# Splitting the attention row maxima before their transpose in a two-layer cross-attention network

**Trace summary.** One profiled execution on the slowest core, in us unless ns is written; L12 is line 12 of the kernel. 1 busy time (PEld: TensorE's weight loads), 2 busy tenths in 40 slices (PEclk: granted clock), 3 DMA queues, 4 the chain that ended last, 5 costly groups with the idle time before them and its releaser, 6 DMA issues.

```text
span 640.3 us, 10086 instructions
## 1 busy us (share of the span) xinstructions
PE 486.1 (76%) x3635; PEld 329.0 (51%) x3635; DVE 371.6 (58%) x872; ACT 316.5 (49%) x642; POOL 78.5 (12%) x115
## 2 busy tenths in 40 slices
PE   0766984995998887897279998568768269379898
PEld 0433352663656675785132554235556245167797
DVE  7778645655835452334799772267673893465322
ACT  1210580670494735622522778669883507476311
POOL 5460000000001020002195000000001000001000
PEclk9987696896999997998765999857898758679899
DMA  2376062077003020002000000000000000000000
GB/s 61 86 170 141 1 151 53 18 187 168 5 25 62 19 51 20 0 1 78 1 0 3 3 3 3 1 8 5 5 7 4 0 3 8 4 5 2 0 22 21
DMA packets 33545, 22.52 MB, mean 35 GB/s; under 512 B 2696, under 2 KB 33176, under 8 KB 33496
## 3 DMA queue, kind: packets, MB, share of 16 engines
q1 hardware_dynamic: 33368, 21.88, 14.5%
q0 software_dynamic: 128, 0.00, 0.0%
HBM read 14.45 MB, written 6.31 MB: 32 GB/s over the span
## 4 chain that ended last, share of the span: by engine, by line
PE 47%; DVE 26%; DMA 10%; ACT 7%; issue 6%; SPq 4%; POOL 0%; DVEq 0%; ACTq 0%; POOLq 0%
DVE mx L1317 11%; PE bank L916 7%; PE bank L1014 5%; PE bank L1015 5%; PE bank L959 4%; PE bank L952 4%; PE bank L1026 4%; ACT E L1113 3%; DMA Q<-q_parts 3%; PE bank L845 3%; DMA q_parts<-k_rg 3%; PE bank L922 2%; DMA k_parts<-k_rg 2%; PE bank L897 2%; PE bank L846 2%
## 5 line engine op out<-in xcount | busy, mean ns | idle before, releaser
L1113 ACT ACTIVATE E<-bank,qs 128x512 f32<-128x512 f32 x200 | 120.7, 712 | 63.1 <-PE bank L916 35.3
L1317 DVE TENSOR_REDUCE mx<-bank 128x2 f32<-128x512 f32 (+1 forms) x200 | 121.5, 676 | 31.1 <-PE bank L897 31.1
L1113 ACT ACTIVATE E<-bank 128x512 f32<-128x512 f32 x100 | 53.0, 601 | 51.9 <-PE bank L916 33.9
L622 POOL TENSOR_SCALAR ve<-mv 128x2 f32<-128x2 f32 x24 | 5.9, 245 | 484.9 <-DVE mv L1189 484.9
L897 PE MATMUL bank<-v_rg,Q 96*128 96x256 bf16 (+1 forms) x320 | 41.0, 287 | 27.8 <-DVE Q L1288 20.8
L916 PE MATMUL bank<-Q,v_rg 96*128 96x256 bf16 x320 | 52.0, 315 | 6.8 <-DMA Q<-mr 6.3
L1352 DVE TENSOR_SCALAR kx_rg<-E 128x512 bf16<-128x512 f32 x100 | 41.1, 423 | 19.5 <-ACT E L1113 15.1
L1014 PE MATMUL bank<-hA,F1A 128*128 128x256 f32 x160 | 49.2, 389 | 0.0
L897 PE MATMUL bank<-k_rg,Q 96*128 96x256 bf16 x160 | 31.3, 342 | 22.5 <-DMA Q<-q_parts 17.9
L1015 PE MATMUL bank<-hB,F1B 96*128 96x256 f32 x160 | 48.2, 382 | 0.0
L897 PEld LDWEIGHTS bank<-v_rg,Q 96*128 96x128 bf16 x320 | 24.1, 120 | 43.7 <-issue 22.7
(11 more groups left out here) (184 smaller groups left out, 879.9 us busy)
## 6 DMA issues: line engine op xcount, KB each, us to landing
Q<-q_parts SPq DMA_DIRECT2D x24, 240.0 KB
k_parts<-k_rg SPq DMA_DIRECT2D x15, 240.0 KB, 3.4
k_rg<-k_parts SPq DMA_DIRECT2D x12, 240.0 KB
q_parts<-k_rg SPq DMA_DIRECT2D x8, 240.0 KB, 3.8
Q<-mr SPq DMA_DIRECT2D x72, 10.0 KB
kx_rg<-k_parts SPq DMA_DIRECT2D x3, 240.0 KB
x<-in_x SPq DMA_DIRECT2D x1, 640.0 KB, 4.2
F1A<-in_L_xattn_ff_w SPq DMA_DIRECT2D x1, 640.0 KB, 6.5
```

What stands on the lines that cost most here:

```text
L1113: A(E[:, i % RING, :], p[:, :], ACT.Exp, scale=SCALE if a < 2 else qs[:, 8:9]).then_inc(*done)
L1317: V.tensor_reduce(mx[:, n % 2, per * u:per * u + per], bank(stage, key)[:, :].rearrange("p (f w) -> p f w", w=w), X, ALU.max, negate=True) ...
```

**Starting point.**

- time, three runs: 639.98, 643.04, 648.57 us; median 643.04 us
- profiled execution, span: 640.3 us
- PE busy: 486.1 us (76%)
- VectorE (DVE) busy: 371.6 us (58%)
- ScalarE (ACT) busy: 316.5 us (49%)
- GpSimd (POOL) busy: 78.5 us (12%)
- chain that ended last: PE 47%, DVE 26%, DMA 10%, ACT 7%, issue 6%, SyncE's queue 4%
- mean granted TensorE clock: 0.848

**Computes.**

```python
def attention(x, ctx, Wq, Wk, Wv, Wo, bo, heads):      # layer 1; layer 0 is the same without fq_*
    q = fq_sym(x @ Wq); k = fq_sym(ctx @ Wk); v = fq_sym(ctx @ Wv)
    ...                                                  # heads apart
    scores = jnp.einsum('bhnd,bhmd->bhnm', q, k) * dh ** (-0.5)
    w = jax.nn.softmax(scores, axis=-1)
    w = fq_zero(w)                                       # delta = max(w) / 255, over the whole tensor
    out = jnp.einsum('bhnm,bhmd->bhnd', w, v)
    return out.transpose(0, 2, 1, 3).reshape(b, n, c) @ Wo + bo
h = attention(layer_norm(x, ...), layer_norm(x, ...), Wq1, Wk1, Wv1, Wo1, bo1, heads); x = x + h
h = attention(layer_norm(x, ...), ctx, Wq2, Wk2, Wv2, Wo2, bo2, heads);               x = x + h
x = x + geglu_ff(layer_norm(x, ...), W1, b1, W2, b2)
```

**Patch.** VectorE now splits the maxima in `mx` as they lie (128 x 40, from SBUF) into `mxp`, three parts beside each other for each half of the tokens. TensorE multiplies each half, 128 x 60 bf16, with a bf16 identity, which gives the transposed parts on 60 partitions. ScalarE copies them from PSUM to `mr` as bf16, and SyncE sends from there, 20 partitions for each part. VectorE makes the bf16 identity at the start. `lrow` keeps its operations; its waits are counted apart. The plan of tasks is the same.

```diff
--- before.py
+++ after.py
@@ -440,6 +440,7 @@
                              "ctxk": lambda k: int(k < 2)})
     max_no = counts(plan, {"maxrow": 1})
     row_no = counts(plan, {"maxrow": 1, "lrow": 1})
+    lrow_no = counts(plan, {"lrow": 1})
     round_no = counts(plan, {"round": 1})
     mask_no = {e: counts(plan, {"mask": lambda k, e=e: int(e in mask_shares(k))}) for e in ("vector", "scalar", "pool")}
     gelu_no = counts(plan, {"gelu": lambda k: int(not by_chunk(*k)), "gate": lambda k: int(by_chunk(*k[:2]))})
@@ -492,7 +493,10 @@
         selS = sb("selS", [128, G, 32])
         selX = sb("selX", [128, G, 64])
         mx = sb("mx", [128, 2, 2 * H])
-        mr = sb("mr", [H, 2, 3, N], BF16)
+        mxr = sb("mxr", [128, 2, H])
+        mxp = sb("mxp", [128, 2, 2, 3, H], BF16)
+        identb = sb("identb", [128, 128], BF16)
+        mr = sb("mr", [3 * H, 2, 3, N], BF16)
         mres = sb("mres", [H, N])
         st = sb("st", [128, NT, 6])
         mv = sb("mv", [128, NT, 2])
@@ -562,6 +566,7 @@
         round_in = sem("round_in")
         mask_in = {e: sem(f"mask_{e}") for e in ("vector", "scalar", "pool")}
         mr_in = sem("mr_in")
+        split_in = sem("split_in")
         rows_in = [sem("rows_in0"), sem("rows_in1")]
         wmax_v, ln_in = sem("wmax_v"), sem("ln_in")
         gelus, gated = sem("gelus"), sem("gated")
@@ -793,9 +798,12 @@
                     a, b = key
                     n = row_no[stage, key]
                     r = first_row(a) + (3 if stage == "lrow" else 0)
-                    sp.wait_ge(mr_in, n + 1)
+                    if stage == "maxrow":
+                        drained(sp, stage, key)
+                    else:
+                        sp.wait_ge(mr_in, lrow_no[stage, key] + 1)
                     for i in range(3):
-                        sp.dma_start(Q[r + i:r + i + 1, :, b * N:b * N + N], mr[:, n % 2, i, :]
+                        sp.dma_start(Q[r + i:r + i + 1, :, b * N:b * N + N], mr[H * i:H * i + H, n % 2, 0, :] if stage == "maxrow" else mr[0:H, n % 2, i, :]
                                      ).then_inc(rows_in[n % 2], 16)
                 elif stage == "down" and key == (0, B - 1):
                     filled(sp, stage, key)
@@ -898,10 +906,12 @@
                     last.then_inc(bank_full, 1)
                 elif stage == "maxrow":
                     a, b = key
-                    drained(pe, "score", (a, b, UNITS[a % 2] - 1))
+                    n = max_no[stage, key]
+                    pe.wait_ge(split_in, n + 1)
                     for k in range(2):
-                        last = turn(p[0:H, 128 * k:128 * k + 128], mx[:, max_no[stage, key] % 2, H * k:H * k + H],
-                                    ident[:, :])
+                        last = mm(p[0:3 * H, 128 * k:128 * k + 128],
+                                  mxp[:, n % 2, k, :, :].rearrange("p i h -> p (i h)"), identb[:, :],
+                                  start=True, stop=True)
                     last.then_inc(bank_full, 1)
                 elif stage == "exp":
                     a, rnd, b, u = key
@@ -1038,7 +1048,7 @@
                 return p[0:CH, :].rearrange("p (c t) -> p c t", c=2)
 
             for stage, key in plan:
-                if stage in Banks.USES and stage not in ("pv", "out1", "quant", "wmax", "maxrow", "out3", "down",
+                if stage in Banks.USES and stage not in ("pv", "out1", "quant", "wmax", "out3", "down",
                                                          "score"):
                     filled(act, stage, key)
                     p = bank(stage, key)
@@ -1103,6 +1113,11 @@
                     for h in range(*mask_shares(key)["scalar"]):
                         last = A(Q[0:CH, h, s], Qi[:, h // 10, s], ACT.Copy, scale=mask[:, h % 10:h % 10 + 1])
                     last.then_inc(mask_in["scalar"], 1)
+                elif stage == "maxrow":
+                    n = row_no[stage, key]
+                    if n >= 2:
+                        act.wait_ge(rows_in[n % 2], 48 * (n // 2))
+                    copy(mr[:, n % 2, 0, :], p[0:3 * H, 0:N]).then_inc(*done)
                 elif stage == "exp":
                     a = key[0]
                     i = ex[stage, key]
@@ -1188,6 +1203,8 @@
                 link(V.bn_stats(st[:, tile, :], x[:, tile, :]))
                 V.bn_aggr(mv[:, tile, :], st[:, tile, :]).then_inc(var_in[tile // 2], 1)
 
+            dve.wait_ge(made, 1)
+            V.tensor_copy(identb[:, :], ident[:, :])
             for lo, hi in ((32, 64), (64, KP)):
                 V.memset(WB[lo:hi, :, :], 0.0)
                 last = V.memset(hB[lo:hi, :], 0.0)
@@ -1317,30 +1334,30 @@
                     V.tensor_reduce(mx[:, n % 2, per * u:per * u + per],
                                     bank(stage, key)[:, :].rearrange("p (f w) -> p f w", w=w), X, ALU.max,
                                     negate=True).then_inc(*release(stage, key))
-                elif stage in ("maxrow", "lrow"):
+                elif stage == "maxrow":
+                    n = max_no[stage, key]
+                    drained(dve, "score", key + (UNITS[key[0] % 2] - 1,))
+                    src = mx[:, n % 2, :].rearrange("p (k h) -> p k h", k=2)
+                    o = mxp[:, n % 2, :, :, :]
+                    link(V.tensor_copy(o[:, :, 0, :], src))
+                    link(V.tensor_tensor(mxr[:, :, :], src, o[:, :, 0, :], ALU.subtract))
+                    link(V.tensor_copy(o[:, :, 1, :], mxr[:, :, :]))
+                    V.tensor_tensor(o[:, :, 2, :], mxr[:, :, :], o[:, :, 1, :], ALU.subtract).then_inc(split_in, 1)
+                    dve.wait_ge(split_in, n + 1)
+                elif stage == "lrow":
                     a, b = key
                     n = row_no[stage, key]
-                    if n:
-                        dve.wait_ge(mr_in, n)
+                    if lrow_no[stage, key]:
+                        dve.wait_ge(mr_in, lrow_no[stage, key])
                     if n >= 2:
                         dve.wait_ge(rows_in[n % 2], 48 * (n // 2))
-                    o = mr[:, n % 2, :, :]
-                    if stage == "maxrow":
-                        filled(dve, stage, key)
-                        src = bank(stage, key)[0:H, 0:N]
-                    else:
-
-                        src = lr[:, b * N:b * N + N]
-                        if b == 0:
-                            dve.wait_ge(ln_in, a - 1)
-                        link(V.tensor_scalar(src, src, qs[0:H, 9:10], None, ALU.mult))
+                    o = mr[0:H, n % 2, :, :]
+                    src = lr[:, b * N:b * N + N]
+                    if b == 0:
+                        dve.wait_ge(ln_in, a - 1)
+                    link(V.tensor_scalar(src, src, qs[0:H, 9:10], None, ALU.mult))
                     link(V.tensor_copy(o[:, 0, :], src))
-                    ins = V.tensor_tensor(mres[:, :], src, o[:, 0, :], ALU.subtract)
-                    if stage == "maxrow":
-                        ins.then_inc(*release(stage, key))
-                        drained(dve, stage, key)
-                    else:
-                        link(ins)
+                    link(V.tensor_tensor(mres[:, :], src, o[:, 0, :], ALU.subtract))
                     link(V.tensor_copy(o[:, 1, :], mres[:, :]))
                     V.tensor_tensor(o[:, 2, :], mres[:, :], o[:, 1, :], ALU.subtract).then_inc(mr_in, 1)
                 elif stage == "exp" and key[1]:
```

**Estimate beforehand.** VectorE, reducing score banks, was taken as the bound. Gains of 4 us (shorter sends) and 3 us (freed VectorE), less 2 us (TensorE stalls) and 1 us (ScalarE, start), gave 4 us gained: 639 us, range 629 to 648.

**Effect.** New time over old: 1.0216, so slower.

The changed kernel takes 656.5 us (median of four runs, 654.69 to 658.63), the kernel before 642.16 us in the same comparison: a ratio of 1.0216, 95% interval 1.0155 to 1.0276. It is 14.3 us slower, where 4 us of gain was forecast; the interval leaves open whether that is more than 2%. The profiled execution took 657.0 us, with a span of 654.2 us.

A forecast was written before the change was run, and what follows sets the result against it.

The forecast's parts named there:

- VectorE bounds the long score stretches, and TensorE only refills banks: Longest score stretches: VectorE reduces one score bank after another, 676 ns each, while TensorE only refills the banks it frees.
- Four operations on 128x40 cost 0.75 us, VectorE saves 12 us: Row-maximum split: four wide operations of 1.5 us become four of about 0.18 us; 0.75 us saved sixteen times, 12 us busy.
- Two float32 transposes, 0.42 us together, become two bf16 matmuls, perhaps 0.2 us less: TensorE's transposes of the row maxima: two in float32, 0.42 us together, become two bf16 matmuls, perhaps 0.2 us less.
- ScalarE gains some 6 us in its idle time: ScalarE: sixteen added copies, each a little under 382 ns, some 6 us, mostly in its idle time.
- The split-to-send time hardly shrinks, and shorter sends gain 4 us: From split to send: 1.6 us becomes about 1.4 us, latency hardly shrinks; yet the sum counts 4 us for shorter sends.
- TensorE must wait for VectorE's backlog, which gives back most of the VectorE time: At the transposes: TensorE waits for reductions and split, banks run empty, VectorE then waits about 0.6 us; 2 us of stalls.
- The strongest way to the other side: TensorE's wait, up to 3.4 us, hits critical stretches in six of sixteen places: 16 to 20 us added, near 657 us.
- The start costs part of 1 us: Kernel start: counted in the sum's 1 us of loss for ScalarE and the start together.

**Why the prediction was wrong.**

The prediction was 639 us, 629 to 648, from a sum of 4 us gained; the kernel took 656.5 us and lost 14.3 us. The main cause is the order between TensorE and VectorE, not the work. Before, TensorE transposed a batch's row maxima as soon as the batch's last reduction was done and ran ahead on the next scores. Now TensorE needs the split (the four VectorE operations that cut the maxima into bf16 parts), and VectorE does the split only where the plan puts that task, behind the next batch's reductions or other work. TensorE's waits at this place grew from 2.9 to 23.6 us. With only this wait put into the kernel before, its split, transposes and queues untouched, the kernel took 652.59 us: 10.3 us slower, ratio 1.0157 (1.0113 to 1.0201), of which some can be a wait of VectorE for the transposes that the changed kernel does not have. With the split moved right behind the last reduction in the last four of the sixteen batches alone (the cross-attention of layer 1), the changed kernel took 649.6 us, 6.9 us less; 5.8 us of that show in the traces of this stretch, in which TensorE's clock was the same low one, 0.50 to 0.52.

Step by step:

- *VectorE bounds the long score stretches, and TensorE only refills banks.* Right, and the reason why the loss is there: in the last four batches VectorE now idles 1.21 us, twice, for want of a full bank.
- *Four operations on 128x40 cost 0.75 us, VectorE saves 12 us.* Right. They took 175, 200, 184 and 201 ns, 0.76 us, and VectorE's busy time fell by 10.9 us. With the source in SBUF the subtraction of 256 columns takes 414 ns and that of 40 columns 200, so some 160 ns do not depend on the columns, by an estimate from these two. The Trainium skill, "VectorE: DVE Perf Modes", section "The TRN2 errata", says that operations with a source in SBUF pay a fixed cost per instruction; these two durations agree.
- *Two float32 transposes, 0.42 us together, become two bf16 matmuls, perhaps 0.2 us less.* The 0.42 us is the second of the two alone; the pair took 0.59 us there, and 0.39 as bf16 in the last four batches. So 0.2 us a pair is right at the lower clock. In the whole trace 7.2 us of transposes became 5.2, where sixteen times 0.2 is 3.2.
- *ScalarE gains some 6 us in its idle time.* The busy time is right, 5.2 us. With the split right behind the last reduction in every batch the kernel took 653.17 us with the copy on ScalarE and 654.92 with it on VectorE, so it is not cheaper there; what its place on ScalarE costs was not shown.
- *The split-to-send time hardly shrinks, and shorter sends gain 4 us.* Missed. The first half and the sum contradict each other, since 1.4 against 1.6 us over sixteen batches is some 3 us. And no such gain shows in the traces: in the last four batches it is 1.64 us from the start of the split to the first send before (521.21 to 522.85) and 1.82 with the change (531.10 to 532.92), as the matmuls and ScalarE's copy now stand behind the split. These 4 us, the largest gain of the sum, were not there.
- *TensorE must wait for VectorE's backlog, which gives back most of the VectorE time.* This is the step that failed, by its size. It was seen and priced at 2 us for all sixteen batches, with a gap of VectorE of about 0.6 us each time. The gap is 1.21 us in the last four batches, and the wait alone, put into the kernel before, cost 10.3 us. And TensorE's own wait was counted as free, because VectorE was the bound. It isn't at the end of such a stretch: TensorE should already be at the exponentials of the first batch while VectorE reduces the last. They now begin 17.3 us after the stretch's first reduction and not 11.4, and this stretch alone lost 4.0 us. In the self-attention of layer 1, where VectorE is the bound for long, a wait of 5.44 us cost only 0.1 us: there the prediction's view held.
- *The strongest way to the other side, 657 us by 16 to 20 us lost to this wait.* This mechanism is what happened, and slower by over 2% had been given a chance of 0.07. That the time agrees to within 1 us is partly luck: its 16 to 20 us are counted from a gain of 4 us that did not come, TensorE waited in ten places and not six, and 1.9 us came with the clock. The wait was there to be read: in the last cross-attention the plan puts the five reductions of the next batch ahead of this batch's split.
- *The start costs part of 1 us.* 1.0 us for the start: VectorE waits for the identity before its first memset (at 2.22 and not 1.25 us), and the first normalisation starts at 10.35 and not 9.38 us.

What stays open: with the split right behind the last reduction in all batches but those of the first cross-attention, and the bf16 identity made behind the first normalisation, the kernel took 647.85 us, still 1.0068 (1.0028 to 1.0109) of the kernel before. That remainder of about 5 us was not taken apart; ScalarE's new copy, which puts the first send later behind the start of the split, is a candidate that no run separates. Part of such differences is TensorE's clock, which falls to 1.2 GHz in different places in each of these kernels: one kernel with the split right behind the last reduction ran in 643.88 us at a mean clock of 0.851 and in 652.93 us at 0.835. Of the 14.3 us, 1.9 could be read in the traces as clock, around 236 to 240 us, and the four runs of the changed kernel had 0.836 to 0.848 where the profiled run before had 0.848; the whole share of the clock was not isolated. Nor were the 4.4 us in layer 0 that are neither the start nor this clock.

**What to carry to other kernels.**

When work moves from behind a matmul to ahead of it, ask what the matmul's engine now waits for and where that work stands in the other engine's queue: an in-order TensorE is held for everything that stands ahead of it. Place the small step right behind its last input, not at the consumer's place in the plan; here this alone turned a loss of 4.0 us in the last four batches into a gain of 1.8. Look also at what then stands behind it: the same move in every batch took 653.17 us, more than in the last four alone (649.6). In its trace the split in the first cross-attention stands ahead of a normalisation, and TensorE waits 2.43 us for that and not 1.39. And a wait on an engine that is not the bound is free only as long as its queue holds nothing that the next stage needs.

**What the runs showed of the hardware.**

TensorE's granted clock has two levels here, and which one holds moves with small changes in the work around it. With the split ahead of a normalisation in the first cross-attention TensorE waited 2.43 us for that and not 1.39, and then ran from 212 to 216 us at 0.50 (1.2 GHz), two float32 matmuls of 256 columns in 1.22 us and not 0.60. From the transposes that had waited to the same transposes of the next tokens it took 7.36 us (212.31 to 219.67), where the kernel before took 4.15 (208.14 to 212.29). In the kernel that also made the identity later, with the same wait at this place (2.44 us), the clock stayed at 1.00 and the way took 4.36 us. So the lower clock cost 3.0 us here, and a wait of this length alone does not bring it. The Trainium skill, "TensorE: Matmul & The Clock Gate", section "What's actually happening", has it that the gate is at either of two rates, 1.2 and 2.4 GHz, and never between; the durations above, twice as long at 0.50, agree.
